# Heads fetched by image group from two queues, and squares turned on TensorE, in the orthogonal attention stage of a vision tower

## The chip, the cores and the metric

The kernel runs on one core of one Trainium2 chip. The core has TensorE (PE: matmul, its weight loads apart as PEld), VectorE (DVE), ScalarE (ACT), GpSimd (POOL) and SyncE (SP, which here only issues DMAs). Each engine works through its own instructions in order and waits on semaphores; DMAs are issued from the queues of SP and ACT and run on 16 DMA engines that all queues share. The metric is the device time of one execution in microseconds (us).

## What is computed

A tower of four layers over 64 images of 16 tokens and 192 features: patch embedding, then for each layer an attention and a feed-forward part, each with a residual and a layer norm. The change touches the attention of the third layer, in which queries and keys are made orthogonal per image and head:

```python
def _L2_attn_ref(x, qkv_w, qkv_b, grassman_scale, conv_w, conv_b, proj_w, proj_b):
    ...
    H, d = (NUM_HEADS, C // NUM_HEADS)                      # 12 heads of 16
    qkv = (x @ qkv_w.T + qkv_b).reshape(Bs, Ns, 3, H, d).transpose(2, 0, 3, 1, 4)
    q, k, v = (qkv[0], qkv[1], qkv[2])
    qgr = jnp.linalg.qr(q, mode='reduced')[0]
    kgr = jnp.linalg.qr(k, mode='reduced')[0]
    dots = jnp.einsum('bhnd,bhmd->bhnm', qgr, kgr)
    attn_g = dots * dots * grassman_scale
    cat = jnp.concatenate([attn_g, attn_g], axis=1)
    mixed = jnp.einsum('oc,bcnm->bonm', conv_w, cat) + conv_b[None, :, None, None]
    attn = jax.nn.softmax(mixed, axis=-1)
    out = jnp.einsum('bhnm,bhmd->bhnd', attn, v)
    out = out.transpose(0, 2, 1, 3).reshape(Bs, Ns, C)
    return out @ proj_w.T + proj_b
```

## The kernel before, in words

The 1024 tokens lie in 8 tiles of 128 (TILES; four pairs of tiles, PAIRS). The layers run one after the other; within a stage the order of each engine is written out by hand in a block, and between blocks all engines meet at a barrier. The function concerned is `grassmann_attention` (from L1020). All its semaphores are in the dictionary `k`.

Its first block goes from tokens to images. TensorE makes queries and keys of the eight tiles (L1072, 384 columns), ScalarE copies each tile out to `tok` (L1086, counted by `qkc`), then the same for the values (L1078, L1089, `VA`). The orthogonalisation wants one image with half of the heads on each of the 128 partitions (64 images times 2 halves), which is another order than the tokens'. So SP stores `tok` to the DRAM tensor `heads_there` pair by pair (L1113, rows of 384 floats), waits until all four stores have landed, and fetches it back into `rows_in` (trace name `qr_in`) by `load_heads` (L1051): four DMAs, one for each half and for queries or keys, each of 1024 runs of 96 floats. All four land on the semaphore `k["a"]`. Then ScalarE and VectorE each reorder six of the twelve head slots into `A` (L1092, L1134). After this VectorE works alone for a long time: 15 Householder steps (L1150 on) and 15 steps backwards that build the dots `R`, with a small square root on ScalarE in each forward step. TensorE has nothing to do there.

At the end of the block (semaphore `done`) ScalarE squares the dots into `R2` (L1097, trace name `qr_squares`). The squares must go back to tokens on partitions: SP and ACT each store one half to the DRAM tensor `dots_back` (L1057) and, when both have landed, each fetch half of the tiles into `D2`, a view of `tok` (L1064). Then the block ends.

The second block starts behind the barrier. GpSimd sets the row of ones of `DT` (L1204), on which TensorE waits before 10 warming matmuls (`keep_warm`, L245: matmuls of 128x448 whose result nobody reads). Then for each tile `turn_squares` (L1217) turns the squares to features on partitions, ScalarE scales them into `DT` (`squares_out`, L1273), `mix` (L1225) mixes the heads, VectorE subtracts the maximum (`less_maximum`, L1307 and L1308), ScalarE takes the exponent (L1279), VectorE builds and turns the weights (L1328 to L1334, `PT`), TensorE applies them to the values (L1252), VectorE divides (L1313), and the output is turned, copied and projected (L1231, L1284, L1238) and added to `X` (L1320). This loop over the tiles is skewed by hand: in turn i TensorE does the values of tile i, `mix(i + 2)`, `turn_output(i - 1)`, `turn_squares(i + 3)`, two warming matmuls and `project_output(i - 1)`. The stage's last instruction is the eighth L1320; the layer norm of the next block (L368) follows a barrier.

## Time and profile before

| | us |
|---|---|
| median of 3 runs | 1354.73 (1350.36 to 1367.59) |
| the profiled execution | 1352.85 |
| its span in the trace | 1351.1 |
| busy in it: PE, PEld, DVE, ACT, POOL | 899.5, 737.3, 802.9, 366.8, 109.4 |

The mean granted clock of TensorE over the span is 0.819 of full speed. The kernel is a sequence of stages with different limits, so the shares over the span say little about this stage. It is read by windows and by the timeline, whose rows are "start, duration, engine, line, operation, output<-input, shapes, count, and in brackets the idle time just before and what ended it". Times in the timeline count from the start of the span. The profile's last chain of waits covers only the last one per cent of the span and does not reach the stage.

### The profile page before, as it was taken

The numbers are of one execution on the slowest core, as the hardware profiler recorded it, in microseconds if no ns is written. First come the engines' busy times: TensorE is split into PE (matmuls) and PEld (weight loads), VectorE is DVE, ScalarE is ACT, GpSimd is POOL, SyncE is SP. The second block draws the span as 40 slices with busy tenths as digits, with TensorE's granted clock in tenths as the row PEclk, the third lists the DMA queues.
The fourth block names the chain that finished last, engine by engine and source line by source line (L and its number), as shares of the span: only waits on it lengthen the run. The fifth ranks groups of instructions, "written<-read, shape, count | busy, mean of one in ns | idle before, by whom it ended". The sixth has DMA issues, their size and how long they took to land. (4 is left out here: it accounts for less than half of the span.)

```text
span 1351.1 us, 29337 instructions
## 1 busy us (share of the span) xinstructions
PE 899.5 (67%) x12303; PEld 737.3 (55%) x12303; DVE 802.9 (59%) x1878; ACT 366.8 (27%) x636; POOL 109.4 (8%) x56
## 2 busy tenths in 40 slices
PE   6985779478786600000007759999999898499994
PEld 5653446367675400000005538888989665388884
DVE  1566777555564199989964534444543467556565
ACT  0216223132331300000002126555554122134331
POOL 1001101100000000000000011222210000023110
PEclk9996868778998855555558859999999799699998
DMA  4012000100000500000010211111100000121100
GB/s 140 4 41 71 1 2 5 45 2 2 2 3 2 112 0 0 0 0 0 0 47 3 83 41 42 42 41 41 41 0 0 0 4 24 50 71 36 36 1 24
DMA packets 18127, 35.74 MB, mean 26 GB/s; under 512 B 7054, under 2 KB 13463, under 8 KB 17818
## 3 DMA queue, kind: packets, MB, share of 16 engines
q1 hardware_dynamic: 14588, 31.36, 7.5%
q10 hardware_dynamic: 3424, 2.71, 0.7%
q8 instruction: 88, 1.44, 0.5%
q14 instruction: 27, 0.22, 0.1%
HBM read 30.92 MB, written 3.15 MB: 25 GB/s over the span
## 5 line engine op out<-in xcount | busy, mean ns | idle before, releaser
L245 PE MATMUL PS<-mask_block,identb 128*128 128x448 bf16 x364 | 101.0, 417 | 271.6 <-POOL DT L1204 247.9
L245 PEld LDWEIGHTS PS<-mask_block,identb 128*128 128x128 bf16 x364 | 40.1, 112 | 312.8 <-issue 286.6
L1743 DVE TENSOR_TENSOR moe_hl<-moe_hf,moe_hh 128x512 fp32r<-128x512 f32 x96 | 91.5, 965 | 73.8 <-ACT moe_hh L1726 73.8
L1700 PE MATMUL PS<-moe_wl,moe_hh 128*128 128x192 f32 x384 | 105.6, 275 | 0.0
L1700 PE MATMUL PS<-moe_wh,moe_hl 128*128 128x192 f32 x384 | 105.5, 275 | 0.0
L1700 PE MATMUL PS<-moe_wh,moe_hh 128*128 128x192 f32 x384 | 105.3, 274 | 0.0
L1726 ACT ACTIVATE moe_hf<-PS,w_lasting 128x512 f32<-128x512 f32 x96 | 67.0, 698 | 56.0 <-PE PS L1619 36.4
L1700 PEld LDWEIGHTS PS<-moe_wh,moe_hh 128*128 128x128 f32 x384 | 74.2, 193 | 0.7
L1700 PEld LDWEIGHTS PS<-moe_wl,moe_hh 128*128 128x128 f32 x384 | 74.1, 193 | 0.6
L1700 PEld LDWEIGHTS PS<-moe_wh,moe_hl 128*128 128x128 f32 x384 | 74.1, 193 | 0.0
L1726 ACT ACTIVATE moe_hh<-PS,w_lasting 128x512 fp32r<-128x512 f32 x96 | 67.0, 697 | 0.0
L1752 DVE SCALAR_TENSOR_TENSOR X<-PS,GX,X 128x192 f32<-128x192 f32 x64 | 22.3, 410 | 72.8 <-PE PS L1700 72.8
L1819 PE MATMUL PS<-glu_wh,glu_hh 128*128 128x192 f32 x192 | 52.5, 273 | 1.4 <-DVE glu_hl L1875 1.4
L1819 PE MATMUL PS<-glu_wl,glu_hh 128*128 128x192 f32 x192 | 52.6, 274 | 0.0
L1819 PE MATMUL PS<-glu_wh,glu_hl 128*128 128x192 f32 x192 | 52.6, 274 | 0.0
L851 PE MATMUL PS<-w_qkvh,XH 97*128 97x384 f32 x96 | 36.5, 380 | 21.8 <-PEq L132 12.6
L1615 PE MATMUL PS<-XH,moe_wh 128*128 128x512 f32 x96 | 39.5, 412 | 13.0 <-POOL moe_wl L1650 8.5
L1650 POOL TENSOR_TENSOR moe_wl<-raw,moe_wh 128x1536 fp32r<-128x1536 f32 x8 | 27.9, 3487 | 246.7 <-ACT moe_wh L1639 246.7
L1888 DVE SCALAR_TENSOR_TENSOR X<-PS,GX,X 128x192 f32<-128x192 f32 x96 | 35.5, 411 | 20.8 <-PE PS L1819 20.8
L1869 DVE TENSOR_TENSOR glu_hf<-PS,glu_sg 128x512 f32<-128x512 f32 x36 | 24.7, 687 | 31.6 <-ACT glu_sg L1844 31.6
L1650 POOL TENSOR_TENSOR glu_wl<-raw,glu_wh 128x1536 fp32r<-128x1536 f32 x6 | 21.0, 3495 | 255.0 <-ACT glu_wh L1639 255.0
L1875 DVE TENSOR_TENSOR glu_hl<-glu_hf,glu_hh 128x512 fp32r<-128x512 f32 x36 | 30.4, 843 | 17.7 <-ACT glu_hh L1848 17.7
(341 smaller groups left out, 2328.3 us busy)
## 6 DMA issues: line engine op xcount, KB each, us to landing
raw<-in_moe_w SPq DMA_DIRECT2D x8, 768.0 KB, 4.3
raw<-in_moe_w SPq DMA_DIRECT2D x8, 576.0 KB, 5.3
raw<-in_gu SPq DMA_DIRECT2D x6, 768.0 KB, 4.4
raw<-in_down SPq DMA_DIRECT2D x6, 384.0 KB, 5.1
w_w_qkv<-in_w_qkv SPq DMA_DIRECT2D x1, 1728.0 KB
patches<-in_patches ACTq DMA_DIRECT2D x2, 768.0 KB, 11.6
patches<-in_patches SPq DMA_DIRECT2D x2, 768.0 KB, 14.6
heads_there<-qr_tok SPq DMA_DIRECT2D x4, 384.0 KB, 2.4
```

Source lines behind the costliest of these rows:

```text
L245: pe.matmul(PS[:, bank, 0:(H + 2) * GROUP], identb[:], mask_block[:], start=True, stop=True, skip_group_check=True)
L851: last = pe.matmul(PS[:, bank, 0:HB], u[0:KB, c, ts], v[:, c, block * HB:(block + 1) * HB], start=(m == 0), stop=(m == len(terms) - 1))
L1615: pe.matmul(PS[:, bank, :], wh[:, 0, columns], XH[:, 0, n], start=True, stop=False)
L1650: pool.tensor_tensor(wl1[:].rearrange("p c n -> p (c n)"), raw1[j][:], wh1[:].rearrange("p c n -> p (c n)"), ALU.subtract).then_inc(k["low ...
L1700: last = pe.matmul(PS[:, 4 + 2 * half + t // 2, (t % 2) * D:(t % 2 + 1) * D], h[:, half, f, t * P:(t + 1) * P], w[:, f, :], start=(m == 0) ...
L1726: act.activation(dst, PS[:, (n * FC + f) % 4, :], ACT.Gelu, bias=moe_b1[:, bass.ds(i * 2 + j, 1), f]).then_inc(k["gelu"], 1)
L1743: dve.tensor_tensor(hL[:, half, f, :], hF[:, f % 2, :], hH[:, half, f, :], ALU.subtract).then_inc(k["low"], 1)
L1752: dve.scalar_tensor_tensor(xt, PS[:, 4 + 2 * half + t // 2, (t % 2) * D:(t % 2 + 1) * D], GX[:, bass.ds(i * 2 + j, 1), half * HALF_TILES + ...
L1819: last = pe.matmul(PS[:, 4 + bank, (t % 2) * D:(t % 2 + 1) * D], h[:, half, b, t * P:(t + 1) * P], w[:, r, :], start=(m == 0), stop=(m == ...
L1869: dve.tensor_tensor(hF[:, c % 2, :], PS[:, 2 * (c % 2) + 1, :], sg[:, c % 2, :], ALU.mult).then_inc(k["hf"], 1)
L1875: dve.tensor_tensor(hL[:, steps[n][1], u, :], hF[:, c % 2, :], hH[:, steps[n][1], u, :], ALU.subtract).then_inc(k["hl"], 1)
L1888: dve.scalar_tensor_tensor(xt, PS[:, 4 + bank, (t % 2) * D:(t % 2 + 1) * D], GX[:, bass.ds(i * 4 + j * 2 + e, 1), half * HALF_TILES + t], ...
```

## The change

The heads: the weights of queries and keys are permuted on the host (`by_half`), so that each token's 384 columns are ordered by half first. `heads_there` becomes (tile, half, token, 192). `store_heads` stores each pair of tiles as four rows of 192 floats per partition, with a semaphore of its own for each pair; `load_heads` fetches one pair of tiles and one half, that is 16 images, each of them 16 tokens x 192 floats = 3072 floats in one run. There are eight such DMAs where there were four: SP issues the four of half 0 between its stores, ACT the four of half 1 between its copies. ScalarE then reorders five head slots instead of six, and VectorE seven.

The squares: no trip through DRAM. ScalarE squares in four pieces of 384 per partition; TensorE turns each piece with four transposes into one PSUM bank; VectorE (pieces 0 and 1) and ScalarE (2 and 3) copy them, scaled, into a `DT` that now holds all 1024 tokens. TensorE's warming matmuls (24 instead of 10) start at a new semaphore `soon`, which VectorE raises in its last backward step.

The two blocks are one: no barrier between them, the row of ones is set at the start, and the loop over the tiles has no `turn_squares` and no `squares_out` any more. The two warming matmuls in the loop stand ahead of `turn_output` now, and six more ahead of the loop.

```diff
@@ -1018,12 +1018,11 @@
...
+            k = {n: sem("gr_" + n) for n in ("qk", "qkc", "v", "vc", "a", "perm", "dve", "ss", "root", "squares", "soon", "done",
                                              "mixsum", "pad", "dt", "dtc", "mixed", "expin", "expd", "pt", "pv", "yn", "yt",
                                              "ytc", "proj", "added", "dve2")}
-            k["qb"] = [sem(f"gr_back_{m}") for m in range(2)]
-            there = nc.dram_tensor("heads_there", (TOKENS, 2 * D), FP32).ap()
-            back = nc.dram_tensor("dots_back", (TOKENS, D), FP32).ap()
+            k["to"] = [sem(f"gr_there_{m}") for m in range(PAIRS)]
+            there = nc.dram_tensor("heads_there", (TILES, 2, P, D), FP32).ap()
             NP = H // 2
...
-                    eng.dma_start(rows_in[half * 64:(half + 1) * 64, :, which * NP:(which + 1) * NP, :].rearrange("b n c d -> b n (c d)"),
-                                  image_rows(there, half, which, KC)).then_inc(k["a"], 16)
-
-            def store_squares(eng, half):
-
-                eng.wait_ge(k["squares"], 1)
-                eng.dma_start(image_rows(back, half, 0, KC), R2[half * 64:(half + 1) * 64].rearrange(
-                    "b n c d -> b n (c d)")).then_inc(k["qo"], 16)
-
-            def load_squares(eng, m):
-
-                eng.wait_ge(k["qo"], 32)
-                ts = slice(m * TILES // 2, (m + 1) * TILES // 2)
-                eng.dma_start(D2[:, ts, :], back.rearrange("(t p) c -> p t c", p=P)[:, ts, :]).then_inc(k["qb"][m], 16)
-
+            DT = local("DT", [KB, 2, TOKENS])
+            MX = local("MX", [P, 2, H, SEQ])
+            inverse = local("inverse", [P, 2, H])
+            PIECE = 4
+            ACT_HEADS = 5
+
+            def store_heads(eng, m):
+
+                ts = slice(2 * m, 2 * m + 2)
+                eng.wait_ge(k["qkc"], 2 * m + 2)
+                eng.dma_start(there[ts].rearrange("t h p c -> p (t h) c"),
+                              tok[:, ts, :].rearrange("p t (h c) -> p (t h) c", h=2)).then_inc(k["to"][m], 16)
+
+            def load_heads(eng, m, half):
+
+                n = IMAGES // PAIRS
+                eng.wait_ge(k["to"][m], 16)
+                eng.dma_start(rows_in[half * IMAGES + m * n:half * IMAGES + (m + 1) * n].rearrange("b n c d -> b (n c d)"),
+                              there[2 * m:2 * m + 2, half].rearrange("t (b n) c -> t b (n c)", n=SEQ)).then_inc(k["a"], 16)
+
+            def piece(ap, q):
+
+                return ap[:, q * PIECE:(q + 1) * PIECE]
+
+            def square_source(q):
+
+                return R[:, :, q * PIECE:(q + 1) * PIECE, :].rearrange("p c n m -> p n c m")
+
+            def tokens_of(q):
+
+                return DT[0:KC, :, :].rearrange("k h (b n) -> k h b n", n=SEQ)[:, :, :, q * PIECE:(q + 1) * PIECE]
+
+            def turned_squares(q):
+
+                return PS[0:KC, q, :].rearrange("k (n h b) -> k h b n", n=PIECE, h=2)
+
+            MB, TB, OB = 4, 5, 6
+            YB = (7, 0)
             with nc.Block() as block:
                 @block.tensor
                 def _(pe):
...
+                    landed(pe, "l2_proj", "ident", "mix_a")
+                    pe.wait_ge(k["vc"], TILES)
+                    pe.wait_ge(k["soon"], 1)
+                    keep_warm(pe, 24)
+                    for q in range(PIECE):
+                        pe.wait_ge(k["squares"], q + 1)
+                        for n in range(PIECE):
+                            last = pe.transpose(PS[0:KC, q, n * P:(n + 1) * P],
+                                                R2[:, q * PIECE + n].rearrange("p c m -> p (c m)"), ident[:])
+                        last.then_inc(k["dt"], 1)
+                    pe.wait_ge(k["pad"], 1)
+                    pe.wait_ge(k["dtc"], PIECE)
+
+                    def mix(i):
+                        if i < TILES:
+                            at_least(pe, k["expin"], i)
+                            for c in range(2):
+                                last = pe.matmul(PS[:, MB, 0:D], DT[:, c, i * P:(i + 1) * P], mix_a[:, c, :], start=(c == 0), stop=(c == 1))
+                            last.then_inc(k["mixed"], 1)
+
...
+                    mix(0)
+                    mix(1)
+                    keep_warm(pe, 6, 1)
+                    for i in range(TILES):
+                        pe.wait_ge(k["pt"], i + 1)
+                        at_least(pe, k["yn"], i - 1)
...
+                        last.then_inc(k["pv"], 1)
+                        mix(i + 2)
+                        keep_warm(pe, 2, 1)
+                        if i > 0:
+                            turn_output(i - 1)
+                            project_output(i - 1)
+                    turn_output(TILES - 1)
+                    project_output(TILES - 1)
+
                 @block.scalar
                 def _(act):
                     for t in range(TILES):
                         act.wait_ge(k["qk"], t + 1)
                         act.activation(tok[:, t, :], PS[:, t, 0:2 * D], ACT.Copy).then_inc(k["qkc"], 1)
+                        if t in (5, 7):
+                            load_heads(act, (t - 5) // 2, 1)
                     for t in range(TILES):
                         act.wait_ge(k["v"], t + 1)
                         act.activation(VA[:, t, :], PS[:, t, 0:D], ACT.Copy).then_inc(k["vc"], 1)
-                    act.wait_ge(k["vc"], TILES)
-                    act.wait_ge(k["a"], 64)
-                    act.activation(A[:, 0:NP], rows_in[:, :, 0:NP, :].rearrange("p n c d -> p c d n"), ACT.Copy).then_inc(k["perm"], 1)
+                        if t in (1, 4):
+                            load_heads(act, 2 + t // 4, 1)
+                    act.wait_ge(k["a"], 2 * PAIRS * 16)
+                    act.activation(A[:, 0:ACT_HEADS], rows_in[:, :, 0:ACT_HEADS, :].rearrange("p n c d -> p c d n"),
+                                   ACT.Copy).then_inc(k["perm"], 1)
                     for j in range(M - 1):
                         act.wait_ge(k["ss"], j + 1)
                         act.activation(root[:], sums[:], ACT.Sqrt).then_inc(k["root"], 1)
                     act.wait_ge(k["done"], 1)
-                    act.activation(R2[:], R[:].rearrange("p c n m -> p n c m"), ACT.Square).then_inc(k["squares"], 1)
-                    store_squares(act, 1)
-                    load_squares(act, 1)
+                    for q in range(PIECE):
+                        act.activation(piece(R2, q), square_source(q), ACT.Square).then_inc(k["squares"], 1)
+                    landed(act, "l2_scale")
+                    for q in (2, 3):
+                        act.wait_ge(k["dt"], q + 1)
+                        act.activation(tokens_of(q), turned_squares(q), ACT.Copy, scale=l2_scale[0:KC, 0:1]).then_inc(k["dtc"], 1)
+
...
+                    pool.memset(DT[KC:KB, :, :], 1.0).then_inc(k["pad"], 1)
+                    pool.wait_ge(k["pad"], 1)
 
                 @block.sync
                 def _(sp):
                     for m in range(PAIRS):
-                        sp.wait_ge(k["qkc"], 2 * m + 2)
-                        ts = slice(2 * m, 2 * m + 2)
-                        sp.dma_start(there.rearrange("(t p) c -> p t c", p=P)[:, ts, :], tok[:, ts, :]).then_inc(k["to"], 16)
-                    sp.wait_ge(k["to"], 64)
-                    load_heads(sp, 0)
-                    load_heads(sp, 1)
+                        store_heads(sp, m)
+                        if m > 0:
+                            load_heads(sp, m - 1, 0)
+                    load_heads(sp, PAIRS - 1, 0)
                     load(sp, "l3")
                     load(sp, "moe_b2")
-                    store_squares(sp, 0)
-                    load_squares(sp, 0)
-                    sp.wait_ge(k["qb"][0], 16)
-                    sp.wait_ge(k["qb"][1], 16)
+                    sp.wait_ge(k["a"], 2 * PAIRS * 16)
 
                 @block.vector
...
-                    dve.wait_ge(k["a"], 64)
-                    st.link(dve.tensor_copy(A[:, NP:NM], rows_in[:, :, NP:NM, :].rearrange("p n c d -> p c d n")))
+                    dve.wait_ge(k["a"], 2 * PAIRS * 16)
+                    st.link(dve.tensor_copy(A[:, ACT_HEADS:NM], rows_in[:, :, ACT_HEADS:NM, :].rearrange("p n c d -> p c d n")))
                     dve.wait_ge(k["perm"], 1)
 
                     def product(x, y, shape):
@@ -1187,131 +1274,33 @@
                         st.link(dve.tensor_reduce(wl, t, AX.X, ALU.add))
                         t = product(spread(tq, m), along(wl, m), (NP, m, m))
                         st.link(dve.tensor_tensor(d, d, t, ALU.subtract))
+                        if j == 0:
+                            dve.sem_inc(k["soon"], 1)
                         t = product(d, along(h, m), (NP, m, m))
                         st.link(dve.tensor_reduce(wr, t, AX.X, ALU.add))
                         t = product(spread(wr, m), along(th, m), (NP, m, m))
                         st.link(dve.tensor_tensor(d, d, t, ALU.subtract))
                     dve.sem_inc(k["done"], 1)
-
-
-            DB, MB, TB, OB, YB = range(5)
-            DT = local("DT", [KB, 2, P])
...
-                    def turn_squares(i):
-                        if i < TILES:
-                            at_least(pe, k["dtc"], i)
-                            for c in range(2):
-                                last = pe.transpose(PS[0:KC, DB, c * P:(c + 1) * P], D2[:, i, c * KC:(c + 1) * KC], ident[:])
-                            last.then_inc(k["dt"], 1)
-
...
-                        mix(i + 2)
-                        if i > 0:
-                            turn_output(i - 1)
-                        turn_squares(i + 3)
-                        keep_warm(pe, 2)
-                        if i > 0:
...
+                    landed(dve, "l2_scale")
+                    for q in (0, 1):
+                        dve.wait_ge(k["dt"], q + 1)
+                        dve.tensor_scalar(tokens_of(q), turned_squares(q), l2_scale[0:KC, 0:1], None, ALU.mult).then_inc(k["dtc"], 1)
+
...
-    o["l2_qkv"] = chunks(a["L2_attn_qkv_w"].T, a["L2_attn_qkv_b"])
+    by_half = np.concatenate([np.arange(2 * D).reshape(2, 2, KC).transpose(1, 0, 2).reshape(-1), np.arange(2 * D, 3 * D)])
+    o["l2_qkv"] = chunks(a["L2_attn_qkv_w"].T[:, by_half], a["L2_attn_qkv_b"][by_half])
```

Three places show where instructions moved. In these rows a wait carries the name by which its semaphore's number was first used in the program, so it is not the name in `k`; a shape is that of the output, "x4" is four such rows on end.

SP's queue at the head of the stage, stores and loads between tokens and images, as a difference:

```order
-L1113 DMA heads_there<-qr_tok 128x2x384 [waits emb_turned] x4
-L1051 DMA qr_in<-heads_there 64x16x96 [waits in_patches_1]
-L1051 DMA qr_in<-heads_there 64x16x96 x3
+L1200 UNCONDITIONAL_BRANCH [waits barrier_Pool_Activation_PE_DVE_SP_release]
+L1050 DMA heads_there<-qr_tok 128x4x192 [waits emb_turned] x2
+L1057 DMA qr_in<-heads_there 16x1x3072 [waits l0_qv]
+L1050 DMA heads_there<-qr_tok 128x4x192 [waits emb_turned]
+L1057 DMA qr_in<-heads_there 16x1x3072 [waits l0_qw]
+L1050 DMA heads_there<-qr_tok 128x4x192 [waits emb_turned]
+L1057 DMA qr_in<-heads_there 16x1x3072 [waits l0_qadd]
+L1057 DMA qr_in<-heads_there 16x1x3072 [waits l0_left]
```

The loads stand between the stores now, each behind one earlier store instead of all, with 16 runs of 3072 where there were 1024 of 96 in each. ACT has four more of these loads, behind its copies of tiles 5 and 7 and its value copies of tiles 1 and 4.

ScalarE's queue from the squares to the first exponent, before:

```order
L1097 ACTIVATE qr_squares<-qr_dots 128x1536 [waits l0_score]
L1057 DMA dots_back<-qr_squares 1024x1x96 [waits l0_qkt]
L1064 DMA qr_tok<-dots_back 128x4x192 [waits l0_expin]
L1066 UNCONDITIONAL_BRANCH
L1265 UNCONDITIONAL_BRANCH [waits barrier_Pool_Activation_PE_DVE_SP_release]
L1273 ACTIVATE DT<-PS,w_lasting 96x256 [waits l0_pv,in_lasting]
L1273 ACTIVATE DT<-PS,w_lasting 96x256 [waits l0_yt,l0_pv]
L1279 ACT_TABLE_LOAD
L1279 ACTIVATE MX<-MX 128x192 [waits l0_ytc]
```

and now:

```order
L1167 ACTIVATE qr_squares<-qr_dots 128x384 [waits l0_score]
L1167 ACTIVATE qr_squares<-qr_dots 128x384 x3
L1171 ACTIVATE DT<-PS,w_lasting 96x128x4 [waits l0_pt,in_lasting]
L1171 ACTIVATE DT<-PS,w_lasting 96x128x4 [waits l0_pt]
L1176 ACT_TABLE_LOAD
L1176 ACTIVATE MX<-MX 128x192 [waits l0_yt] x3
```

The two DMAs and the barrier between them are gone, one square is four, and the table load for the exponent follows the two copies into `DT` directly.

TensorE's queue from the last value matmul to the second mix, before:

```order
L1078 MATMUL PS<-w_l,XT 128x192
L1066 UNCONDITIONAL_BRANCH
L1207 UNCONDITIONAL_BRANCH [waits barrier_Pool_Activation_PE_DVE_SP_release]
L245 MATMUL PS<-mask_block,identb 128x448 [waits in_l2,l0_pt,in_lasting]
L245 MATMUL PS<-mask_block,identb 128x448 x9
L1217 MATMUL PS<-w_lasting,qr_tok 96x128 x2
L1225 MATMUL PS<-w_l,DT 128x192 [waits l0_yn]
L1225 MATMUL PS<-w_l,DT 128x192
L1217 MATMUL PS<-w_lasting,qr_tok 96x128 [waits l0_yn]
L1217 MATMUL PS<-w_lasting,qr_tok 96x128
L1225 MATMUL PS<-w_l,DT 128x192 [waits l0_ytc,l0_yn]
```

and now (L1101 stands four times in this form, of which two are shown):

```order
L1090 MATMUL PS<-w_l,XT 128x192
L245 MATMUL PS<-mask_block,identb 128x448 [waits in_patches_0,in_l2,l0_qkt,in_lasting]
L245 MATMUL PS<-mask_block,identb 128x448 x23
L1101 MATMUL PS<-w_lasting,qr_squares 96x128 [waits l0_sqd]
L1101 MATMUL PS<-w_lasting,qr_squares 96x128 x3
L1101 MATMUL PS<-w_lasting,qr_squares 96x128 [waits l0_sqd]
L1101 MATMUL PS<-w_lasting,qr_squares 96x128 x3
...
L1111 MATMUL PS<-w_l,DT 128x192 [waits l0_pv,l0_expd]
L1111 MATMUL PS<-w_l,DT 128x192
L1111 MATMUL PS<-w_l,DT 128x192 [waits l0_yt]
L1111 MATMUL PS<-w_l,DT 128x192
L245 MATMUL PS<-mask_block,identb 128x448 x6
```

All 16 transposes stand ahead of the first mix, which waits for all of them to be copied; before, two transposes sufficed for a mix.

## Rows read from the trace of the kernel before

**Rows 1.** The page: the span.

```profile
span 1351.1 us, 29337 instructions
```

**Rows 2.** Windows: five engines' busy us (count), PE clock, DMA share, GB/s.

```profile
474.10:697.60 223.50, 0.00 (x0) 0.00 (x0) 211.54 (x360) 4.37 (x16) 0.00 (x0) 0.50 0.00 0
716.40:753.70 37.30, 29.70 (x874) 22.87 (x872) 21.45 (x72) 9.58 (x24) 0.00 (x0) 0.91 0.01 3
```

**Rows 3.** Timeline, heads to images: start, us, engine, line, operation, [idle before].

```profile
450.18 8.10 SPq L1113 DMA_DIRECT2D heads_there<-qr_tok  x4
...
457.41 0.49 ACT L1086 ACTIVATE qr_tok<-PS 128x384 f32<-128x384 f32 x1 [0.80 <-PE PS L1072]
...
460.37 4.26 SPq L1051 DMA_DIRECT2D qr_in<-heads_there  x4
...
471.17 2.81 ACT L1092 ACTIVATE qr_a<-qr_in 128x1536 f32<-128x1536 f32 x1 [8.23 <-DMA qr_in<-heads_there]
471.18 1.48 DVE L1134 COPY qr_a<-qr_in 128x1536 f32<-128x1536 f32 x1 [23.93 <-DMA qr_in<-heads_there]
...
474.09 0.36 DVE L1154 TENSOR_TENSOR qr_col<-qr_a 128x192 f32<-128x192 f32 x1 [1.43 <-ACT qr_a L1092]
```

**Rows 4.** Source L1113, its landing times; windows as in rows 2.

```profile
DMA to landing us min/median/max: 2.4/2.4/2.5
...
461.00:462.00 1.00, 1.00 (x8) 1.00 (x7) 0.00 (x0) 0.37 (x2) 0.00 (x0) 1.00 0.11 26
757.00:758.00 1.00, 1.00 (x7) 0.54 (x6) 0.93 (x10) 0.00 (x0) 0.00 (x0) 1.00 1.02 422
```

**Rows 5.** DMA view of 239 to 247 us: packets, and the transfers issued.

```profile
DMA packets 147, 0.60 MB, mean 75 GB/s; under 512 B 17, under 2 KB 18, under 8 KB 146
...
w_wide<-in_wide SPq DMA_DIRECT2D x1, 580.0 KB, 3.8
w_w_projb<-in_w_projb SPq DMA_DIRECT2D x1, 0.8 KB
```

**Rows 6.** Timeline, from the last dots to the first values.

```profile
695.77 1.76 DVE L1193 TENSOR_TENSOR qr_dots<-qr_dots,qr_t 128x1536 f32<-128x1536 f32 x1
697.62 1.48 ACT L1097 ACTIVATE qr_squares<-qr_dots 128x1536 f32<-128x1536 f32 x1 [105.88 <-DVEq L1194]
...
705.06 0.38 SPq L1064 DMA_DIRECT2D qr_tok<-dots_back  x1
...
710.45 3.89 PE L245 MATMUL PS<-mask_block,identb 128*128 128x448 bf16 x10 [247.88 <-POOL DT L1204]
...
715.39 0.92 PE L1225 MATMUL PS<-w_l,DT 97*128 97x192 f32 x4 [0.62 <-ACT DT L1273]
...
716.15 0.38 PE L1217 MATMUL PS<-w_lasting,qr_tok 128*96 128x128 f32 x2
716.42 0.36 DVE L1307 TENSOR_REDUCE smax<-PS 128x12 f32<-128x192 f32 x1 [18.89 <-PE PS L1225]
...
720.25 0.99 PE L1252 MATMUL PS<-VA,PT 32*32 32x16 f32 x96 [1.82 <-DVE PT L1334]
```

**Rows 7.** Timeline, turns of the loop over the tiles, and its end.

```profile
724.21 1.48 PE L1252 MATMUL PS<-VA,PT 32*32 32x16 f32 x96 [1.23 <-DVE PT L1334]
...
729.61 0.99 PE L1252 MATMUL PS<-VA,PT 32*32 32x16 f32 x96
...
737.91 0.99 PE L1252 MATMUL PS<-VA,PT 32*32 32x16 f32 x96 [0.22 <-DVE PT L1334]
...
742.06 0.99 PE L1252 MATMUL PS<-VA,PT 32*32 32x16 f32 x96 [0.22 <-DVE PT L1334]
...
753.25 0.36 DVE L1320 TENSOR_TENSOR X<-PS,X 128x192 f32<-128x192 f32 x1 [1.25 <-PE PS L1238]
```

**Rows 8.** Timeline of the next layer norm: copies of 512 elements out of PSUM.

```profile
762.49 0.69 DVE L386 CAST XH<-PS 128x512 fp32r<-128x512 f32 x1
762.55 0.59 ACT L398 ACTIVATE XT<-PS 96x512 f32<-96x512 f32 x1 [0.50 <-PE PS L412]
```

129 lines of the change are left out of this document (38 added, 91 removed).

## The prediction

> **What bounds the stage now.** I read the windows first, to cut the stage into parts, then the timeline at its two seams, then the DMA view and DMA windows for the price of a byte. The span is 1351.1 us [rows 1]; the profiled execution took 1352.85, so 1.75 lie around the span. Between 474.1 and 697.6 us VectorE is busy for 211.5 of 223.5 us while TensorE does nothing at a granted clock of 0.50, that is 1.2 GHz [rows 2]. The change leaves this arithmetic alone. What it can move is what stands ahead of that piece, and what stands behind it.
>
> Ahead: VectorE's first step starts at 474.09. It waited for ScalarE's reordering (2.81 us from 471.17), and both engines waited for the fetched heads until 471.17; ScalarE had been idle for 8.2 us and VectorE for 23.9 [rows 3]. The last query and key tile was copied out at 457.90, so from there to 471.17 the path is DMA: a store, then the four loads, which SP took 4.26 us to issue [rows 3].
>
> Behind: the dots are complete at 697.53 (695.77 + 1.76). The square ends at 699.10, the second trip is issued at 705.06, the warming matmuls start at 710.45, the first mix at 715.39, the first maximum at 716.42 and the first values at 720.25 [rows 6]. So 22.72 us pass from the dots to the first values. The loop ends with the add at 753.25 + 0.36 = 753.61 [rows 7], 33.36 us after 720.25.
>
> **Part 1, the heads.** A load's source is now (2 tiles, 8 images, 3072 floats) and its destination 16 partitions. The question that decides this part is how many of the 16 DMA engines carry it. The trace shows that a transfer does not always use all: in the DMA view of 239 to 247 us two transfers are issued, one of 128 rows and one of a single row, and there are 17 packets under 512 B, all of them completions, since the row of the single-row transfer is 768 B: 16 + 1 [rows 5]. A transfer is thus divided by its outermost rows. No transfer of before has 2 on one side and 16 on the other, so the bounds are 2 engines and 16. I take 2, because a division has to cut both sides alike and the source has only two outermost parts, and I take the same two engines for all eight loads, as nothing in them differs but the offsets.
>
> The price of a byte: the window 757 to 758 us moves 422 GB/s at a DMA share of 1.02, in rows of 4 to 6 KB, so one engine carries about 26.4 GB/s [rows 4]. The eight loads together are 1,572,864 B. Over 16 engines that is 3.7 us; over two it is 786,432 B each, 29.8 us.
>
> The Trainium skill states on its page "DMA: Bandwidth & Descriptors", section "Why a DMA increments its semaphore by 16 and not by 1", that a transfer runs on the largest number up to 16 that divides the slowest dimension of both sides, and on the lowest-numbered engines. By that rule this change puts all heads on the same two engines, and the sum comes out as below; without it the rows leave 2 or 16 open. The single-row transfer of rows 5 agrees with it.
>
> When it starts: the first store is issued at 450.18 and lands 2.4 us later [rows 3, 4], at 452.6. SP issues the second store ahead of the first load, so I put that load at 453.2. Data follows the issue of a load by about 1.6 us: the old ones are issued from 460.37, and in 461 to 462 there are only 26 GB/s [rows 3, 4]. So data flows from about 454.8. Two of the four stores (393,216 B each on 16 engines, 0.9 us on each at the same price) stand in SP's queue between loads and pass through the same two engines, 1.9 us. As there is always a further load queued, the two engines should never run dry: 454.8 + 29.8 + 1.9 + 0.4 for the completion = 486.9 us, 15.7 later than 471.17. ScalarE reorders five slots instead of six, 2.34 us instead of 2.81, and VectorE seven in 1.73, hidden under it. Part 1 costs 15.7 - 0.5 = **+15.2 us**. ScalarE holds back value copies while it waits for a store's semaphore; the heads land later anyway, so this costs nothing here, and if they landed early it would cost a few copies of 0.3 to 0.5 us. The load of the next layer's weights queues behind on SP and nobody waits for it in this stage.
>
> With 16 engines, the last store (issued by 458.0, landed at 460.5) would be followed by the last load on ACT at about 461.3, data at 462.9, and landing at 463.9: -7.3, and -0.5 for the reordering, **-7.8 us**.
>
> **Part 2, the squares.** Counted from the last dot. ScalarE squares four pieces of 384; a copy of 384 takes 0.49 [rows 3], so they end at 0.58, 1.09, 1.60 and 2.11 (1.48 before for all [rows 6]). The 24 warming matmuls start with `soon`, four VectorE operations of about 1.8 us ahead [rows 6], 7.1 us. Ten of them took 3.89 us at the low clock, and within 6 us of their start two transposes took 0.38 [rows 6]; so I take it that the clock rises under them and that they end before the first piece. Transposes at 0.19 each: four pieces end at 1.41, 2.17, 2.93 and 3.69. Copies of 512 out of PSUM take 0.69 on VectorE and 0.59 on ScalarE [rows 8]: VectorE is done with its two at 2.93, ScalarE with the fourth at 4.35. Then the first mix starts at 4.40, the first maximum 1.03 later (as 715.39 to 716.42) at 5.43, and the first values 3.83 after that (as 716.42 to 720.25 [rows 6]) at 9.26, against 22.72. That is **-13.5 us**. No queue trip, no barrier and no late memset is left in it. If the clock stays low, 24 x 0.39 = 9.4 us of warming end 2.3 us after the dots instead of before 0.65, and 16 transposes take about 0.32 each, 2 us more: -9.9.
>
> **Part 3, the loop.** A turn goes from values to values in 4.15 us (737.91 to 742.06) [rows 7]: values, mix, maximum, weights, all serial between TensorE and VectorE. The transposes and copies of the squares that leave the loop lie beside this ring, so I book 0. The warming matmuls now stand ahead of the transpose of the output, which may push the projection against the next values by 0.1 us a turn. One turn at the low clock took 5.40 (724.21 to 729.61) [rows 7], and such a dip can move.
>
> Sum: 1352.85 + 15.2 - 13.5 + 0 = 1354.6 us. The median of the runs shown is 1354.73, 0.14% above the profiled execution; I predict 1355.
>
> **The rivals.**
> *All 16 engines carry a load* (or the load is split otherwise over all). For it: all other large transfers of this stage have outermost counts that 16 divides, and nothing in the rows excludes that the sixteen partitions alone count. Against: the outermost 2. Time: 1352.85 - 7.8 - 13.5 = 1331.6.
> *Two engines, but another pair for each load.* For it: nothing in the rows shows which engines a narrow transfer gets. Then a load takes 3.7 us by itself (98,304 B per engine), the last ones land at about 462.9 + 3.7 + 0.4 = 467.0, -4.2 - 0.5: 1352.85 - 4.7 - 13.5 = 1334.7.
> *The clock stays low in the joined block.* The loop loses TensorE work, and the first mix waits for all copies. For it: the dip that is there already, a mean clock of 0.91 in the loop [rows 2]. Against: the warming is longer. Price: 3.6 us in part 2 and 1.25 us in six more turns: 1354.6 + 3.6 + 7.5 = 1365.7. It decides against the kernel from the third slow turn.
> *One engine carries everything*, the slower side: 59.6 us of data instead of 29.8, so 1354.6 + 29.8 = 1384.4. It needs a load to be divided by neither side. From 1.5 us more than my 29.8 on, the change is slower at all; from 27 on by over 2%.
>
> **How the numbers follow.** Two per cent is about what a measurement of this kernel can tell from no change; that is below 1327.6 and above 1381.8. Forecast (same two engines) 0.70, with its own range of 1349 to 1362; 16 engines 0.14; changing pairs 0.06; low clock on top of the forecast 0.07; one engine 0.03. The range that leaves out no more than 2 in 10 reaches down to the middle of the case with 16 engines and up to the low clock: 1331 to 1366. Faster by over 2% only if the 16 engines come with a further 4 us: 0.05. Slower by over 2%: one engine and a little: 0.04.
>
> **What would show it.** The head loads landing at 485 to 489 us with a DMA share of about 0.13 (2 of 16) and about 53 GB/s from 455 us on shows part 1; landing before 465 at hundreds of GB/s refutes it. VectorE's first step should start near 489.3. From the end of the last dots to the first values I expect 9 to 10 us; over 12 means that the clock was low or that the copies with their strided reads and writes cost more than 0.7 us. The turns of the loop should stay at 4.15 to 4.3 us. The prediction is wrong above all if the two sides are divided in a way that I have not seen in a row.

## The result, and the profile after

The changed kernel takes 1370.43 us (median of 20 runs, 1350.83 to 1383.13), beside 1357.94 for the kernel before in 20 runs of the same comparison. The ratio is 1.0071, with a 95% interval of 1.0043 to 1.0100: 0.7% or about 10 us slower, where 1355 and no difference were forecast. The ratio compares the fast runs of both kernels only, as some runs of either took over 1.5% more at a lower mean clock; the two medians of all 20 stand 0.9% apart. The profiled executions say 1365.82 against 1352.85. The page of after, its span and the granted TensorE clock in 40 slices of 34 us:

```profile
span 1364.0 us, 29351 instructions
...
PEclk9997767678998855555557568999999999689998
```

Here "PEclk" has one digit for each slice, in tenths of full speed. The windows cut the stage where the prediction cut it (us, then busy time and count of PE, PEld, DVE, ACT, POOL, granted clock, DMA share, GB/s). After:

```profile
0.00:449.00 449.00, 338.75 (x6580) 266.30 (x6580) 256.10 (x663) 118.11 (x206) 26.01 (x26) 0.83 0.09 24
449.00:492.83 43.83, 17.45 (x64) 11.96 (x64) 1.70 (x17) 6.22 (x17) 2.79 (x2) 0.70 0.25 85
470.00:475.00 5.00, 0.00 (x0) 0.00 (x0) 0.00 (x0) 0.78 (x3) 0.00 (x0) 0.50 0.12 51
480.00:485.00 5.00, 0.00 (x0) 0.00 (x0) 0.00 (x0) 0.00 (x0) 0.00 (x0) 0.50 0.52 157
485.00:490.00 5.00, 0.00 (x0) 0.00 (x0) 0.00 (x0) 0.00 (x0) 0.00 (x0) 0.50 0.13 54
495.25:718.94 223.69, 6.62 (x24) 2.78 (x24) 211.69 (x360) 4.38 (x16) 0.00 (x0) 0.51 0.00 0
718.94:727.39 8.45, 4.89 (x31) 3.48 (x31) 4.09 (x11) 5.03 (x9) 0.00 (x0) 1.00 0.01 2
727.39:774.36 46.97, 41.09 (x856) 30.04 (x856) 18.97 (x64) 4.66 (x14) 0.00 (x0) 0.56 0.01 2
774.36:1364.00 589.64, 512.81 (x4770) 435.21 (x4770) 309.96 (x765) 223.20 (x371) 82.11 (x28) 0.93 0.09 33
```

And the same cuts of the kernel before:

```profile
0.00:445.12 445.12, 329.85 (x6580) 259.41 (x6580) 256.68 (x663) 118.66 (x206) 26.00 (x26) 0.85 0.09 24
445.12:471.17 26.05, 17.45 (x64) 12.01 (x64) 1.70 (x17) 6.56 (x17) 1.00 (x1) 0.84 0.61 136
697.53:720.25 22.72, 6.57 (x25) 3.42 (x25) 2.69 (x9) 4.74 (x7) 0.31 (x1) 0.61 0.27 70
720.25:753.61 33.36, 28.46 (x866) 22.02 (x866) 18.76 (x64) 6.79 (x19) 0.00 (x0) 0.90 0.01 3
753.61:1351.10 597.49, 517.15 (x4770) 440.46 (x4770) 309.99 (x765) 222.81 (x371) 82.09 (x28) 0.92 0.09 33
```

The stage is counted from its first matmul (445.12 before, 449.00 after) to the end of its last add, so that what lies ahead of it drops out:

| | before | after | difference |
|---|---|---|---|
| first matmul to VectorE's first step | 28.97 | 46.25 | +17.28 |
| the steps, to the first square | 223.53 | 223.78 | +0.25 |
| first square to first values | 22.63 | 8.36 | -14.27 |
| first values to the last add | 33.36 | 46.97 | +13.61 |
| the stage | 308.49 | 325.36 | +16.87 |
| ahead of it and behind it, unedited | 445.12 + 597.49 | 449.00 + 589.64 | +3.88 - 7.85 |

So the heads cost what was forecast and a little more, the squares gave what was forecast and a little more, and the loop, booked at nothing, costs 13.6 us. The last line is a warning about whole times: the unedited parts execute the same instruction counts, and over all 14 profiles of this study they took 440 to 454 us ahead of the stage and 589 to 613 behind it, longer where the granted clock was lower. Therefore I compare stages, and use the ratios as the second witness.

The heads in the timeline of after (start, us, engine, line, operation, [idle before, and what ended it]):

```profile
457.08 0.74 SPq L1057 DMA_DIRECT2D qr_in<-heads_there  x1
...
473.33 0.78 ACT L1156 ACTIVATE VA<-PS 128x192 f32<-128x192 f32 x3 [10.41 <-DMA heads_there<-qr_tok]
...
478.93 0.41 SPq L205 DMA_DIRECT2D w_l<-in_l  x1
...
492.75 2.39 ACT L1160 ACTIVATE qr_a<-qr_in 128x1280 f32<-128x1280 f32 x1 [13.02 <-DMA qr_in<-heads_there]
492.83 1.69 DVE L1221 COPY qr_a<-qr_in 128x1792 f32<-128x1792 f32 x1 [41.70 <-DMA qr_in<-heads_there]
...
495.25 0.36 DVE L1241 TENSOR_TENSOR qr_col<-qr_a 128x192 f32<-128x192 f32 x1 [0.73 <-ACT qr_a L1160]
```

The heads land 43.8 us after the stage's start instead of 26.05 [rows 3], and with the DMA engines at a share of 0.12 to 0.13 and 51 to 54 GB/s. That is 2 of 16 engines. The squares (timeline rows as before; a row with x16 or x4 holds that many instructions on end):

```profile
711.86 6.62 PE L245 MATMUL PS<-mask_block,identb 128*128 128x448 bf16 x24 [245.41 <-DVEq L1278]
719.03 1.76 ACT L1167 ACTIVATE qr_squares<-qr_dots 128x384 f32<-128x384 f32 x4 [106.06 <-DVEq L1283]
719.60 1.95 PE L1101 MATMUL PS<-w_lasting,qr_squares 128*96 128x128 f32 x16 [1.13 <-ACT qr_squares L1167]
720.36 1.40 DVE L1287 TENSOR_SCALAR DT<-PS,w_lasting 96x512 f32<-96x512 f32 x2 [1.42 <-PE PS L1101]
721.22 1.26 ACT L1171 ACTIVATE DT<-PS,w_lasting 96x512 f32<-96x512 f32 x2 [0.43 <-PE PS L1101]
722.62 0.89 PE L1111 MATMUL PS<-w_l,DT 97*128 97x192 f32 x4 [1.07 <-ACT DT L1171]
```

And the loop. The values at 731.34 still take 0.99 us; the clock falls behind them, and the turn from 736.60 is like all that follow, which the window of 732.90 to 774.36 sums up (columns as above):

```profile
731.34 0.99 PE L1136 MATMUL PS<-VA,PT 32*32 32x16 f32 x96 [1.74 <-DVE PT L1323]
...
736.60 1.48 PE L1136 MATMUL PS<-VA,PT 32*32 32x16 f32 x96
738.01 1.65 PE L1111 MATMUL PS<-w_l,DT 97*128 97x192 f32 x4
739.45 0.95 PE L245 MATMUL PS<-mask_block,identb 128*128 128x448 bf16 x2
740.20 0.63 PE L1117 MATMUL PS<-w_lasting,Y 128*96 128x128 f32 x2
741.30 1.65 PE L1124 MATMUL PS<-w_l,YT 97*128 97x192 f32 x4 [0.47 <-ACT YT L1181]
742.88 1.48 PE L1136 MATMUL PS<-VA,PT 32*32 32x16 f32 x96
```

```profile
732.90:774.36 41.46, 37.31 (x656) 26.82 (x654) 16.53 (x55) 4.30 (x13) 0.00 (x0) 0.50 0.01 2
```

A turn takes 6.28 us instead of 4.15 [rows 7]. The values take 1.48 instead of 0.99 and a mix 1.65 instead of 0.92: TensorE runs at 0.50, 1.2 GHz, and is now itself what the ring waits for. It has one pause in the turn, 0.47 us, in which ScalarE copies the turned output.

### The profile page after: what moved, and what is told of

It is laid out like the page before. It is cut to its first block and busy times, and to the rows that moved or that the text cites. A ratio compares the mean times of both kernels' runs of the same rounds, so it can differ in the third digit from the quotient of the medians.

```text
span 1364.0 us, 29351 instructions
## 1 busy us (share of the span) xinstructions
PE 921.6 (68%) x12323; PEld 749.8 (55%) x12323; DVE 804.2 (59%) x1880; ACT 364.0 (27%) x633; POOL 110.9 (8%) x56
## 5 line engine op out<-in xcount | busy, mean ns | idle before, releaser
L245 PE MATMUL PS<-mask_block,identb 128*128 128x448 bf16 x384 | 112.0, 435 | 268.3 <-DVEq L1278 245.4
L245 PEld LDWEIGHTS PS<-mask_block,identb 128*128 128x128 bf16 x384 | 43.8, 117 | 314.8 <-issue 288.4
L1864 DVE TENSOR_TENSOR glu_hl<-glu_hf,glu_hh 128x512 fp32r<-128x512 f32 x36 | 30.4, 845 | 17.7 <-ACT glu_hh L1837 17.7
```

The costliest lines, as they stand in the source:

```text
L245: pe.matmul(PS[:, bank, 0:(H + 2) * GROUP], identb[:], mask_block[:], start=True, stop=True, skip_group_check=True)
L1864: dve.tensor_tensor(hL[:, steps[n][1], u, :], hF[:, c % 2, :], hH[:, steps[n][1], u, :], ALU.subtract).then_inc(k["hl"], 1)
```

## The experiments

Two questions: what the heads' time depends on, and why the clock stays low in the loop. Theories for the second: the loop order (the warming matmuls ahead of the transpose of the output leave TensorE nothing to do while ScalarE copies it), the work (two transposes a turn have left the loop), or the late heads, which hold TensorE idle for 17 us more. Every expectation is quoted as it stood before its run. A stage of each kernel is cut as above; "heads" is from its start to ScalarE's reordering. Ratios are whole kernels against the kernel before.

**The loop order alone.**

```diff
                         mix(i + 2)
-                        keep_warm(pe, 2, 1)
                         if i > 0:
                             turn_output(i - 1)
+                        keep_warm(pe, 2, 1)
+                        if i > 0:
                             project_output(i - 1)
```

> The changed kernel with the two warming matmuls of each turn of the loop back between turn_output and project_output, where they stood before; the work of a turn is the same. Theory G (the turns at the low clock last because TensorE now pauses 0.47 us in every turn for the copy of the output, which the warming used to cover): a turn at the low clock has no pause and takes about 5.8 instead of 6.28 us, and the clock rises again within the loop, so that the later turns take 4.1 to 4.2 us and the loop from first values to last add takes 33 to 37 us instead of 46.6. Rival W (the clock stays low because the loop has less TensorE work, the transposes of the squares having left it): turns stay near 5.8 us at clock 0.50 and the loop takes 42 to 44 us. Heads as in the changed kernel, landing at 43 to 45 us.

The loop took 36.95 us, 10.0 less than after's; the ratio to before is 0.9971 (0.9892 to 1.0050). Values of four turns, and the window over the loop:

```profile
732.86 1.48 PE L1136 MATMUL PS<-VA,PT 32*32 32x16 f32 x96
...
738.66 1.48 PE L1136 MATMUL PS<-VA,PT 32*32 32x16 f32 x96
...
744.39 0.99 PE L1136 MATMUL PS<-VA,PT 32*32 32x16 f32 x96
...
748.54 0.99 PE L1136 MATMUL PS<-VA,PT 32*32 32x16 f32 x96 [0.22 <-DVE PT L1324]
```

```profile
723.14:760.09 36.95, 32.48 (x857) 24.62 (x856) 18.74 (x63) 5.14 (x14) 0.00 (x0) 0.76 0.01 3
```

The clock falls here too, at the second values. But a slow turn has no pause (5.80 us instead of 6.28), and after three of them the clock is back, where after's kernel stays down to the end.

**The work alone:** two transposes a turn put back, ahead of the warming matmuls, whose result nobody reads.

```diff
                         mix(i + 2)
+                        if i + 3 < TILES:
+                            for c in range(2):
+                                pe.transpose(PS[0:KC, 1, c * P:(c + 1) * P], R2[:, i].rearrange("p c m -> p (c m)"), ident[:])
                         keep_warm(pe, 2, 1)
```

> The changed kernel with the two transposes of 128x96 per turn given back (turns 0 to 4, into a bank that nobody reads) ahead of the warming matmuls, and the order left as changed, so that the pause before project_output stays. With e2 (order alone: loop 36.95 us) and e8 (order and transposes: 31.85) and the changed kernel (neither: 46.97) it completes a square. If the two causes add up, the loop takes 40 to 44 us; if either one is enough to bring the clock back, as e7 suggests (transposes with a pause: one slow turn, 34.66), it takes 32 to 37 us.

**Both,** in the order of the kernel before (turn of the output, two transposes, warming, projection):

> The changed kernel with the loop given back the work and order it had before on TensorE: turn_output, then two transposes of 128x96 into a bank that nobody reads (in turns 0 to 4, where turn_squares stood), two warming matmuls, project_output. Heads as in the changed kernel (landing 43 to 45 us after the first matmul). Theory W (the missing transposes let the clock fall): loop 32 to 35 us, at most one or two slow turns, against about 37 in the kernel with only the order restored. Theory G (the pause alone): the loop is no shorter than with the order alone, 35 to 38 us. Either way the stage is 9 to 14 us shorter than in the changed kernel, and the kernel within 0.5% of the one before.

Windows over the loop of the work alone, and of both:

```profile
732.24:764.87 32.63, 26.30 (x866) 20.29 (x866) 18.78 (x64) 4.66 (x14) 0.00 (x0) 1.00 0.01 3
```

```profile
724.48:756.33 31.85, 26.20 (x866) 20.11 (x866) 18.79 (x64) 5.21 (x14) 0.00 (x0) 1.00 0.01 3
```

The clock stays at 1.00 from end to end in both: 32.63 and 31.85 us. The ratios to before are 0.9974 (0.9883 to 1.0064) and 0.9970 (0.9923 to 1.0018). The first rests on two of the kernel's ten runs: the median of all ten is 1374.20 us, beside 1358.90 for the kernel before, so the gain in the stage is not shown for the whole kernel. The work alone has the same pause of 0.47 us in each turn as after, so in this profile the pause by itself did not bring the clock down:

```profile
742.45 0.38 PE L1117 MATMUL PS<-w_lasting,Y 128*96 128x128 f32 x2
743.30 0.92 PE L1124 MATMUL PS<-w_l,YT 97*128 97x192 f32 x4 [0.47 <-ACT YT L1184]
744.32 0.99 PE L1136 MATMUL PS<-VA,PT 32*32 32x16 f32 x96
```

**The pause in the kernel before,** its transposes kept:

```diff
                         mix(i + 2)
-                        if i > 0:
-                            turn_output(i - 1)
                         turn_squares(i + 3)
                         keep_warm(pe, 2)
                         if i > 0:
+                            turn_output(i - 1)
                             project_output(i - 1)
```

> The kernel before with one thing moved: in each turn of the loop over the tiles turn_squares and the two warming matmuls stand ahead of turn_output, so that project_output follows turn_output directly, as in the changed kernel. Work of a turn unchanged, heads and squares as before. Theory G (the pause for the output's copy keeps the clock down): once the clock has fallen, turns take 6.3 us and more with a pause of 0.47 us in each, and the loop takes 40 to 50 us instead of 33.4; the kernel is 5 to 15 us slower. Rival W (it is the missing transposes): the clock comes back as before after about one slow turn, loop 33 to 36 us, time unchanged within 0.3%.

The loop took 34.66 us (33.36 before), the stage 310.03. The whole kernel, however, was slower: ratio 1.0163 (1.0050 to 1.0276), in four runs. Rival W had the loop right and the unchanged time wrong; theory G had a slower kernel, but not by a slow loop. In its profile the unedited part behind the stage took 612.9 us at a clock of 0.87, beside 597.5 at 0.92 before. The trace shows where: in the two stretches of 40 us from 360 to 440 us behind the stage's end the granted clock was 0.65 and 0.67, beside 0.95 and 0.96 before. The profiles of the work alone (0.65 and 0.76, part behind 608.3 us) and of the loop order alone (0.66 and 0.88, 608.2 us) have the same dip in code that no edit touched; after has 1.00 and 0.94 there. What brings it on, and whether it is in every run, is not shown. It is why the stage, and not the whole time, is compared here.

**The old heads in the new kernel:** the four stores and four loads of before, all else as after.

```diff
-                    for m in range(PAIRS):
-                        store_heads(sp, m)
-                        if m > 0:
-                            load_heads(sp, m - 1, 0)
-                    load_heads(sp, PAIRS - 1, 0)
+                    for m in range(PAIRS):
+                        sp.wait_ge(k["qkc"], 2 * m + 2)
+                        ts = slice(2 * m, 2 * m + 2)
+                        sp.dma_start(there.rearrange("(t p) c -> p t c", p=P)[:, ts, :], tok[:, ts, :]).then_inc(k["to"], 16)
+                    sp.wait_ge(k["to"], 64)
+                    load_heads(sp, 0)
+                    load_heads(sp, 1)
```

> The changed kernel with the heads' part undone: stores of two tiles in rows of 384 floats, four loads of 64 partitions x 16 runs of 96 floats behind all stores, all from SP, as before. The squares' part and the joined block stay. Expected by every theory: heads land 26 us after the stage's first matmul (43.8 in the changed kernel), 8 to 9 us from the last dots to the first values. Theory G+W (the loop's clock does not depend on when the heads land): the loop from first values to last add still falls to the low clock and takes over 40 us, so that the stage takes about 308.5 - 14.3 + 8 to 14 = 302 to 308 us, and this part alone is worth little. Rival T (the low clock came from the heads landing late): the loop takes 33 to 34 us.

One run, 1359.53 us. The heads land 24.65 us after the start, 1.4 sooner than in the kernel before, and the loop still takes 48.17 with turns of 6.28. The late heads are not the cause of the low clock. The squares (8.80) give their gain without the new heads. The stage is 307.91, 0.6 less than before: 13.8 less for the squares, 14.8 more for the loop, 1.8 less up to VectorE's first step, 0.3 more in its steps.

**The heads with 16 engines:** `heads_there` is laid out by pair, half and token, so that a load's source has 16 outermost parts like its destination (`tok` and the stores are laid out to match; those lines are left out here).

```diff
-            there = nc.dram_tensor("heads_there", (TILES, 2, P, D), FP32).ap()
+            there = nc.dram_tensor("heads_there", (PAIRS, 2, 2 * P, D), FP32).ap()
...
-                              there[2 * m:2 * m + 2, half].rearrange("t (b n) c -> t b (n c)", n=SEQ)).then_inc(k["a"], 16)
+                              there[m, half].rearrange("(b n) c -> b (n c)", n=SEQ)).then_inc(k["a"], 16)
```

> The changed kernel with one thing different: the two tiles of a pair lie behind each other in the DRAM tensor (pair, half, 256 tokens, 192), so that a head load's source is 16 runs of 3072 floats like its destination, and not 2 x 8. Bytes, number of DMAs, queues and their order stay. Theory A (the division by the outermost counts put all loads on two DMA engines): the last load lands 18 to 20 us after the stage's first matmul instead of 43.8, no window shows a DMA share of 0.13 at 53 GB/s, the stage gets 23 to 25 us shorter. Rival (few destination partitions, or the two queues against each other, limit the loads): landing stays above 35 us after the first matmul. Both: the loop over the tiles is as in the changed kernel, since nothing of it is touched.

**And with 8:** one tile a load, so 8 outermost parts and 16 loads.

```diff
-                n = IMAGES // PAIRS
+                n = IMAGES // TILES
...
-                              there[2 * m:2 * m + 2, half].rearrange("t (b n) c -> t b (n c)", n=SEQ)).then_inc(k["a"], 16)
+                for t in (2 * m, 2 * m + 1):
+                    eng.dma_start(rows_in[half * IMAGES + t * n:half * IMAGES + (t + 1) * n].rearrange("b n c d -> b (n c d)"),
+                                  there[t, half].rearrange("(b n) c -> b (n c)", n=SEQ)).then_inc(k["a"], 16)
```

> The changed kernel with each head load split in two, one per tile: source and destination are 8 runs of 3072 floats, 16 loads in all. Theory A: such a load uses 8 DMA engines; 196,608 B on each at 26.4 GB/s are 7.4 us of data in all, windows show shares of up to 0.5 and 211 GB/s, and the last load lands 21 to 24 us after the stage's first matmul. If the number of DMA engines did not follow the outermost count, landing would stay near 43.8 us or (all 16) come at 18 to 20. More issues on ACT and SP cost up to 1 us each there.

The heads took 24.85 us with 16, 31.63 with 8, and 43.75 with 2. The number of engines follows the outermost counts of both sides: the share of 0.13 is gone with 16, and with 8, between the last stores and the weights of the next layer, five windows of 1 us show shares of 0.37 to 0.64, on average 0.49, which is 8 of 16. One of them:

```profile
468.00:469.00 1.00, 0.00 (x0) 0.00 (x0) 0.00 (x0) 0.77 (x3) 0.00 (x0) 1.00 0.52 98
```

Both landed later than expected (18 to 20 and 21 to 24), and the stage with 16 got 17.2 us shorter than after's, not 23 to 25. With 16 the ratio to before is 0.9933 (0.9883 to 0.9984), with 8 there is one run of 1353.23. The 24.85 are 6 us more than the 18.8 that the forecast's rival had for 16 engines. Windows of the kernel with 16, behind its last store; the load of the next layer's weights, issued at 468.91, is in flight beside the heads:

```profile
470.00:472.00 2.00, 0.00 (x0) 0.00 (x0) 0.00 (x0) 0.00 (x0) 0.00 (x0) 0.77 0.89 117
472.00:474.00 2.00, 0.00 (x0) 0.00 (x0) 0.00 (x0) 0.00 (x0) 0.00 (x0) 0.50 0.77 124
```

The engines are busy for 0.77 to 0.89 of the time and move 117 to 124 GB/s, where they moved 422 at a share of 1.02 in [rows 4]. So it is not the number of engines that limits them here.

**Spread destinations:** as with 16 engines, but each load writes 16 partitions that are 4 apart instead of adjacent. The images come out in another order, and the kernel does nothing to put them back. The part of the line that differs:

```diff
-rows_in[half * IMAGES + m * n:half * IMAGES + (m + 1) * n]
+rows_in[half * IMAGES + m:half * IMAGES + m + PAIRS * (n - 1) + 1:PAIRS]
```

> e1_heads16 with the 16 destination partitions of a load 4 apart (m, m + 4, ... m + 60 of the half) instead of adjacent; the images then lie on other partitions than the rest assumes, so the output of this stage is that of permuted images, and the time alone is read. Theory Q (a load to 16 adjacent partitions is limited on the side of SBUF): windows at a DMA share of about 1 move 200 GB/s and more instead of 98 to 136, and the heads land 19 to 22 us after the first matmul instead of 24.85. The Trainium skill, page SBUF - State Buffer, section on the DMA port swizzle, says that four adjacent partitions share a port, so 16 adjacent ones reach 4 ports and these 8. Rival R (12 KB runs out of DRAM are slow on 16 engines): no change, 24 to 26 us. The loop is that of the changed kernel.

```profile
453.00:455.00 2.00, 2.00 (x15) 2.00 (x13) 0.00 (x0) 0.99 (x3) 0.00 (x0) 1.00 0.94 270
...
457.00:459.00 2.00, 0.00 (x0) 0.00 (x0) 0.00 (x0) 0.00 (x0) 0.00 (x0) 0.84 0.99 273
```

273 GB/s at a share of 0.99, with the weights (issued at 455.57) beside the heads as with 16 adjacent partitions: nothing differs but the choice of partitions, and the heads land after 19.03 us, 5.8 sooner (one run). That is the forecast's price for 16 engines nearly to the point. The Trainium skill states on its page "SBUF — State Buffer", section "Door 1: The DMA port swizzle (why `[64,N]` ≈ `[32,N]`)", that four adjacent partitions share one of 16 ports, so that 16 adjacent ones reach 4 ports (104 GB/s in its table) and 64 adjacent ones 8 (196). The two kernels agree with it in direction. As for the size, 117 to 124 is near its 104, but 273 is well above its 196, and in both windows the weights and loads for both halves were mixed, so neither is a clean reading of its figures.

**Few wide loads:** one load of 64 partitions for each half, after eight stores of one tile each. SP issues the one, ACT the other behind its fourth value copy; the loop as after.

```diff
-                    for m in range(PAIRS):
-                        store_heads(sp, m)
-                        if m > 0:
-                            load_heads(sp, m - 1, 0)
-                    load_heads(sp, PAIRS - 1, 0)
+                    for t in range(TILES):
+                        store_heads(sp, t)
+                    load_heads(sp, 0)
```

> The changed kernel with the heads stored tile by tile into a DRAM tensor (half, token, 192), and fetched behind all stores by two loads, one of each queue, of 64 runs of 3072 floats to 64 partitions each. Loop untouched. Theory Q (16 destination partitions are too few: the loads of e1 moved 98 to 136 GB/s at a DMA share of 1): 128 partitions together take 3.7 to 5 us of data, and the heads land 20 to 22 us after the stage's first matmul, 3 to 5 us before e1_heads16's 24.9, although the loads start later. Rival R (runs of 12 KB out of DRAM are slow on 16 engines): a share of 1 moves again only 100 to 150 GB/s, 11 to 15 us of data, and landing is at 28 to 32 us.

One run, 1347.77 us: heads 23.90, loop 47.37. The heads are 1 us sooner than with 16 adjacent partitions and later than the 20 to 22 expected, far from the rival's 28 to 32; the weights were issued right behind them, at 464.53.

**The same with three warming matmuls** between the turn and the projection of the output:

```diff
                         mix(i + 2)
-                        keep_warm(pe, 2, 1)
                         if i > 0:
                             turn_output(i - 1)
+                        keep_warm(pe, 3, 1)
+                        if i > 0:
                             project_output(i - 1)
```

> A candidate: heads as in e10_late64, and in the loop three warming matmuls instead of two, between turn_output and project_output. Expected: heads 20 to 22 us after the first matmul, 8.5 us from dots to first values, loop 32 to 36 us, so a stage of 290 to 295 us against 308.5 before, and a kernel 1.0 to 1.4% faster than before. If the third warming matmul lies on the ring of a turn, turns take 4.3 to 4.5 us instead of 4.15 and the gain is 0.8%.

The loop took 31.84 us instead of 47.37, no slow turn. The heads took 25.83, beyond the 20 to 22 expected and 1.9 more than with the same loads one kernel earlier. Stage 292.3, ratio to before 0.9848 (0.9770 to 0.9925).

**The weights behind the heads:** as the last, with SP's load of the next layer's weights held until the heads have landed.

```diff
                     load_heads(sp, 0)
+                    sp.wait_ge(k["a"], 32)
                     load(sp, "l3")
                     load(sp, "moe_b2")
-                    sp.wait_ge(k["a"], 32)
```

> f1_late64_warm3 with SP's load of the next layer's weights (595 KB) issued only when the heads have landed. In f1 both run together at about 220 GB/s in all. If they share the same limit, 0.6 of 2.2 MB less saves 2 to 2.7 us: landing 23 us after the first matmul instead of 25.8 (f1) and 23.9 (e10). If not, no change within 0.5 us.

One run, 1323.82 us: heads 22.66, loop 33.48, stage 290.8. The two kernels ahead of it, with the same heads, had them after 23.90 and 25.83, so holding the weights back is worth 1.2 to 3.2 us, on three single profiles of which two that should agree are 1.9 apart. The mean granted clock was 0.835 over this one run, against 0.822 over the profile of the last, so its whole time says less than its stage.

**One load** of all 128 partitions, with both of the above:

```diff
-                eng.dma_start(rows_in[half * IMAGES:(half + 1) * IMAGES].rearrange("b n c d -> b (n c d)"),
-                              there[half].rearrange("(b n) c -> b (n c)", n=SEQ)).then_inc(k["a"], 16)
+                eng.dma_start(rows_in.rearrange("b n c d -> b (n c d)"),
+                              there.rearrange("h (b n) c -> (h b) (n c)", n=SEQ)).then_inc(k["a"], 16)
```

> Candidate: e11_l3_behind with the two loads of 64 partitions joined to one of 128 partitions x 12,288 B on SP. The other loads of 128 partitions in this kernel reach 422 GB/s; at that rate the 1.57 MB take 3.7 us and the heads land 21 us after the first matmul. Rival R: the rate stays at 200 to 290 GB/s whatever the shape, since the source was written just before or the runs are long: landing 22 to 24 us. Squares and loop as in f1 (8.4 and 31 to 34 us). Kernel 1.3 to 1.9% faster than before.

```profile
458.92 0.34 SPq L1055 DMA_DIRECT2D qr_in<-heads_there  x1
...
465.68 2.39 ACT L1155 ACTIVATE qr_a<-qr_in 128x1280 f32<-128x1280 f32 x1 [3.75 <-DMA qr_in<-heads_there]
```

```profile
462.00:463.00 1.00, 0.00 (x0) 0.00 (x0) 0.00 (x0) 0.00 (x0) 0.00 (x0) 1.00 0.98 406
```

```profile
700.32:733.12 32.80, 27.85 (x864) 20.92 (x864) 18.77 (x64) 5.21 (x14) 0.00 (x0) 0.95 0.01 3
```

One load that waits for all stores moves 1.5 MB at 406 GB/s and has landed 6.8 us after its issue: 19.87 us after the stage's start, sooner than any pipelined set but the spread one. Stage 287.31, 1330.68 us (median of 6 runs), ratio 0.9800 (0.9735 to 0.9865): 1.3 to 2.7% faster than before, and faster than after. The kernel ahead of it, also with the weights held back, differs in its two loads of 64 partitions; of its five windows at a share near 1, four show 197 to 221 GB/s and one 283, and the heads land 2.8 us later (22.66):

```profile
460.00:461.00 1.00, 0.00 (x0) 0.00 (x0) 0.00 (x0) 0.00 (x0) 0.00 (x0) 0.50 0.97 197
```

The Trainium skill, "SBUF — State Buffer", section "Can I just issue two DMAs to hit both halves?", answers its question with no; this pair agrees.

All kernels, in us; the last two columns are the second witness, relative to after:

| | heads | squares to values | loop | stage | stage against after | ratio against after's, x 1358 |
|---|---|---|---|---|---|---|
| before | 26.05 | 22.63 | 33.36 | 308.49 | -16.9 | -9.6 |
| before, with the pause | 26.12 | 22.65 | 34.66 | 310.03 | -15.3 | +12.5 |
| after | 43.75 | 8.36 | 46.97 | 325.36 | | |
| loop order | 44.93 | 8.72 | 36.95 | 316.89 | -8.5 | -13.6 |
| work | 43.25 | 8.37 | 32.63 | 310.53 | -14.8 | -13.2 |
| both | 42.68 | 8.36 | 31.85 | 309.17 | -16.2 | -13.7 |
| 16 engines | 24.85 | 9.07 | 47.98 | 308.18 | -17.2 | -18.7 |
| 8 engines | 31.63 | 9.10 | 42.59 | 309.62 | -15.7 | |
| old heads | 24.65 | 8.80 | 48.17 | 307.91 | -17.5 | |
| two wide loads | 23.90 | 8.37 | 47.37 | 305.92 | -19.4 | |
| same, 3 warming | 25.83 | 8.36 | 31.84 | 292.3 | -33.1 | -30.3 |
| weights behind | 22.66 | 8.37 | 33.48 | 290.8 | -34.6 | |
| one load | 19.87 | 8.37 | 32.80 | 287.31 | -38.1 | -36.8 |
| spread | 19.03 | 8.36 | 47.99 | 301.65 | -23.7 | |

Between kernels derived from after the two witnesses agree within some 5 us, where that of the work alone rests on two runs (by the medians of all runs that kernel is no faster than after). From before to after they differ by 7, about the 7.85 us by which the unedited part behind the stage was shorter in after's profile. What shortens it stays open. For the kernel before with the pause they are 28 apart, 15 of which are the longer part behind the stage that its profile shows.

## Why the prediction was right or wrong

**Part 1, the heads: right, 2 us short.** Two engines carry all eight loads, at the price that was read off: a share of 0.13 and 53 GB/s, against 2 x 26.4. The first load was issued 8.08 us after the stage's start; the sum had 453.2 - 445.1 = 8.1. The landing was 17.7 us later than before instead of 15.7. The part that failed here is the sentence that the load of the next layer's weights "queues behind on SP and nobody waits for it": SP issued it at 478.93, 13.8 us ahead of the landing, and it shares the two engines with the last loads. It is 594.8 KB, a sixteenth of which is 37.2 KB or 1.4 us at 26.4 GB/s; the window 480 to 485 shows it, 157 GB/s among windows of 54. That is 1.4 of the 2.0. Holding it back gave 1.2 to 3.2 us in another arrangement of the loads; in this one it was not tried. The wait of ScalarE for a store's semaphore (10.41 us) was seen coming and costs nothing, since the heads are later still.

**Part 2, the squares: right.** 8.36 against 22.63, -14.3 where -13.5 was forecast. The clock rose under the 24 warming matmuls (6.62 us for 24 against 3.89 for 10 [rows 6]) and stood at 1.00 throughout. The 0.8 are the transposes: the sum had 0.19 for each, from two alone that took 0.38 [rows 6], 3.0 us for the 16; on end they took 1.95, and the first mix started 3.68 after the last dot instead of 4.40. The copies took what the rows had them take, ScalarE's 0.04 longer.

**Part 3, the loop: wrong, and with it the result.** The step that failed is "I book 0" for the transposes that leave the loop, with at most 0.1 us a turn, not put into the sum, for the new order: together the two cost 13.6 us. The transposes do lie beside the ring, but they were also part of what held the clock up, and a copy of the ring's timing at the full clock says nothing of that. The rival of the low clock was named, with a chance of 0.07, and its price was wrong twice: 1.25 us for a turn, from the one slow turn of before (5.40), where a turn in the new order takes 6.28, 2.13 more; and a further 3.6 in part 2, where the clock was full. That its sum of 1365.7 is the profiled time is luck: it has 3.6 where nothing was lost, and 7.5 for a loop that lost 13.6. By the turns: four of 2.13 are 8.5, the last turn took 4.82 instead of 2.66, the end from the last values to the last add 7.82 instead of 4.74, and the first two turns were 0.15 shorter, which together is the 13.6.

What the runs show of the cause, in four cells of transposes and order, loop times:

| | warming ahead of the turn (pause of 0.47) | warming behind it |
|---|---|---|
| no transposes in the loop | 42.6 to 48.2 (six profiles) | 36.95 (one) |
| two transposes a turn | 32.63; in the kernel before 34.66 | 31.85; in the kernel before 33.36 |

The two edits of the loop were each nearly harmless: one alone costs at most some 5 us (36.95 against 31.85), both together 15 (46.97 against 31.85). With less work the clock falls; with less work and the pause it does not come back. The kernel before had the fall as well, for one turn [rows 7]; in the six it fell in the first or second turn, once in the fourth, and never rose again. Each kernel outside that cell has one profile, so the 5 us are rough; that it takes both for the lasting low clock rests on six profiles against eight, since the three kernels with three warming matmuls in the place where TensorE would pause are on the other side too, 31.84 to 33.48. Why the clock needs both is not shown.

**The rivals.** 16 engines: the rival's 1331.6 rested on 422 GB/s for any load on 16 engines. Made so on purpose, the heads landed 1.2 us sooner than before, not 7.3; the destination of 16 adjacent partitions was the limit, and spread ones gave -7.0. Changing pairs and one engine are excluded by the share of 0.13 up to a landing at 43.8 us. Against the sum of 1354.6 the profiled 1365.8 is 11.2 more: 13.6 loop, 2.1 heads, 0.25 steps, less 0.8 squares and less 4.0 in the unedited parts. The median of the 20 runs is 4.6 above the profiled execution, and that carries it 4.4 past the range's end at 1366. The base of the forecast has a part in that: the kernel before had a median of 1354.73 in the three runs that the prediction used and of 1357.94 in these 20, 3.2 more.

## What to carry to other kernels

Before a DMA is reshaped, write down its outermost count on both sides and which partitions it covers: 2 engines against 16 was 19 us here, and 16 adjacent partitions against 16 that are 4 apart was 5.8. Treat filler on TensorE as load-bearing: when work leaves a loop in which the granted clock already dips, price the loop at the low clock with its own pauses in it, and put filler in the place where TensorE would wait. One wide transfer after all stores can beat eight that are pipelined between them: 19.87 us against 24.85 to adjacent partitions, a part of which is the weights held back; against spread ones it was 0.8 later.

## What was not expected of the hardware

- TensorE was busy for 37.3 of 41.5 us (the window of 732.90 to 774.36) with no pause over 0.5 us in a steady turn, and the granted clock stayed at 0.50 throughout; with the pause of 0.47 us filled it rose after three turns. The Trainium skill, "TensorE: Matmul & The Clock Gate", section "HAM oscillation — how this bites in real kernels", ties such falls to long waits of TensorE. No wait of that kind stands in the rows of this loop; the longest is 1.74 us, ahead of the values at 731.34.
- DMA engines held up by their destination look busy: a share of 0.77 to 0.89 at 117 to 124 GB/s in the kernel with 16 engines, beside 0.98 at 406 with one load of 128 partitions.
- From run to run the mean granted clock of one and the same kernel varied, in 17 runs of the kernel before between 0.787 (the slowest, 1376.1 us) and 0.821 (the fastest had 0.820, 1349.5 us). It limits what single runs can tell of a change worth ten.
